# Attention's q/k part writes as separate SyncE steps, one semaphore per operand read back, and a new step table

**Profile.** How to read it: one execution, slowest core, us unless ns; L and a number is a source line. 1 busy time by engine, 2 the same in 40 slices (tenths; PEclk the granted TensorE clock), 3 DMA queues, 4 the chain that set the end, 5 groups by cost and what they waited for, 6 DMA issues and landing times. The chain is left out here.

```text
span 1756.9 us, 39562 instructions
## 1 busy us (share of the span) xinstructions
PE 1571.9 (89%) x12752; PEld 1102.2 (63%) x12752; DVE 1082.6 (62%) x2655; ACT 718.3 (41%) x1538; POOL 463.7 (26%) x963
## 2 busy tenths in 40 slices
PE   1788898999999997999997998938999997999998
PEld 0456565667777764766765666725777775667666
DVE  3566566678888863344434888837888883443442
ACT  1245455445555552121123666612555555121211
POOL 4111121223333311222212333343333320222221
PEclk9699899999999998999998999967999999899999
DMA  5444444433333320000000000003333320000000
GB/s 174 129 124 115 115 113 117 116 92 91 95 90 93 89 60 1 1 1 0 0 0 1 1 1 0 0 16 93 91 95 89 93 85 28 5 9 6 12 6 12
DMA packets 105564, 99.19 MB, mean 56 GB/s; under 512 B 41193, under 2 KB 90089, under 8 KB 105196
## 3 DMA queue, kind: packets, MB, share of 16 engines
q1 hardware_dynamic: 75868, 90.30, 17.9%
q10 hardware_dynamic: 29584, 7.47, 2.0%
HBM read 69.29 MB, written 27.26 MB: 55 GB/s over the span
## 5 line engine op out<-in xcount | busy, mean ns | idle before, releaser
L551 ACT ACTIVATE PR<-bank 128x512 f32<-128x512 f32 x576 | 337.0, 595 | 273.3 <-PE bank L653 134.8
L385 DVE TENSOR_REDUCE NM<-bank 128x2 f32<-128x512 f32 x384 | 256.5, 684 | 52.5 <-PE bank L653 49.9
L649 PE MATMUL bank<-w_c_masks,w_c_identb 128*128 128x256 bf16 x768 | 217.2, 283 | 39.9 <-DMA k_tile<-k_dram 33.4
L1069 PE MATMUL bank<-w_e_w,q_tile 128*128 128x128 f32 x2048 | 245.7, 278 | 0.0
L1056 ACT ACTIVATE q_tile<-bank,w_e_b 128x512 f32<-128x512 f32 x128 | 88.0, 688 | 385.3 <-PE bank L1044 385.3
L1069 PEld LDWEIGHTS bank<-w_e_w,q_tile 128*128 128x128 f32 x2048 | 233.5, 192 | 14.5 <-issue 14.5
L1044 PE MATMUL bank<-HT,w_e_w 128*128 128x512 f32 x512 | 234.0, 606 | 0.0
L1081 DVE TENSOR_TENSOR YE<-bank,OH 128x512 f32<-128x512 f32 x64 | 44.3, 692 | 221.4 <-PE bank L1069 221.4
L1092 POOL TENSOR_TENSOR X<-X,YE 128x512 f32 (+1 forms) x64 | 81.2, 1268 | 373.1 <-DVE YE L1081 373.1
L388 DVE TENSOR_REDUCE NM<-bank 128x4 f32<-128x512 f32 x192 | 132.1, 688 | 65.4 <-PE bank L659 65.3
L717 PE MATMUL bank<-PR,VP 128*32 128x256 f32 (+1 forms) x3072 | 170.0, 341 | 0.0
(11 more groups left out here) (186 smaller groups left out, 2469.0 us busy)
## 6 DMA issues: line engine op xcount, KB each, us to landing
q_tile<-q_dram SPq DMA_DIRECT2D x96, 288.0 KB
k_tile<-k_dram SPq DMA_DIRECT2D x288, 96.0 KB
q_dram<-parts SPq DMA_DIRECT2D x144, 64.0 KB, 2.0
k_dram<-parts SPq DMA_DIRECT2D x144, 64.0 KB, 2.6
a_dram<-QKVG ACTq DMA_DIRECT2D x16, 384.0 KB, 4.6
RT<-a_dram SPq DMA_DIRECT2D x48, 128.0 KB, 2.7
w_e_w<-e_w SPq DMA_DIRECT2D x2, 1024.0 KB, 6.0
out<-X SPq DMA_DIRECT2D x8, 256.0 KB, 2.3
```

What stands on the lines that cost most here:

```text
L385: dve.tensor_reduce(NM[:, b.m, h:h + 3:2, 1], src[:, :].rearrange("p (h k) -> p h k", h=2), AX.X, ALU.max, negate=True).then_inc(S["score_ ...
L551: act.activation(PR[:, u % PR_RING, :], bank[ST_BANK[u % 2]][:, :], ACT.Exp, scale=SCALE).then_inc(S["exps_done"], 1)
L649: pe.matmul(dst[:, :].rearrange("p (h t) -> p h t", h=2)[:, :, full * P:(full + 1) * P], identb[:, :], mask[:, 0:2, :], start=True, stop=F ...
L1069: mm = pe.matmul(dst[:, t * P:(t + 1) * P], HID[e % 2][:, i, t * P:(t + 1) * P], W["e_w2"][:, c * P:(c + 1) * P], start=False, stop=(i == ...
```

**Old kernel.**

- time, median of 3 runs: 1757.23 us (1755.37 to 1761.79)
- the profiled execution's own time: 1758.64 us
- its span in the profile: 1756.9 us
- mean granted TensorE clock: 0.951 of full speed
- PE busy: 1571.9 us (89%)
- VectorE (DVE) busy: 1082.6 us (62%)
- ScalarE (ACT) busy: 718.3 us (41%)
- GpSimd (POOL) busy: 463.7 us (26%)

**Reference program.**

```python
def _L0_attn_a_ref(x, Wqkv, bqkv, Wproj, bproj):
    x_proj = x @ Wqkv + bqkv
    q = x_proj[:, :, :C].reshape(B, n_head, T, hd)
    k = x_proj[:, :, C:2 * C].reshape(B, n_head, T, hd)
    v = x_proj[:, :, 2 * C:].reshape(B, n_head, T, hd)
    att = jnp.einsum('bhtd,bhsd->bhts', q, k) * (1.0 / jnp.sqrt(jnp.float32(hd)))
    att = jnp.where(causal, att, jnp.float32(-jnp.inf))
    att = jax.nn.softmax(att, axis=-1)
    y = jnp.transpose(att @ v, (0, 2, 1, 3)).reshape(B, T, C)
    return y @ Wproj + bproj
...
def mla_attention(x, Wq, Wdkv, Wuk, Wuv, Wo, ln_g, ln_b):
    q = (x @ Wq.T).reshape(b, t, N_HEADS, HEAD_DIM).transpose(0, 2, 1, 3)
    latent = layernorm(x @ Wdkv.T, ln_g, ln_b)
    k = (latent @ Wuk.T).reshape(b, t, N_HEADS, HEAD_DIM).transpose(0, 2, 1, 3)
    v = (latent @ Wuv.T).reshape(b, t, N_HEADS, HEAD_DIM).transpose(0, 2, 1, 3)
    q, k = apply_rope(q), apply_rope(k)
    scores = jnp.einsum('bhqd,bhkd->bhqk', q, k) / np.sqrt(HEAD_DIM)
    attn = jax.nn.softmax(jnp.where(causal, scores, -jnp.inf), axis=-1)
    out = jnp.einsum('bhqk,bhkd->bhqd', attn, v).transpose(0, 2, 1, 3).reshape(b, t, D_MODEL)
    return out @ Wo.T
...
x = x + _L0_attn_a_ref(_layernorm(x), ...)
x = x + _L0_ffn_ref(_layernorm(x), ...)      # attention M, then experts
x = x + _L0_attn_b_ref(_layernorm(x), ...)   # the mixer
x = x + _L0_ffn_ref(_layernorm(x), ...)      # attention M, then experts
```

**Change tried.** Three things. SP's writes of the parts leave the steps split0 and split1 and become steps of their own, parts0 and parts1, with places in the table. The read-back of q, k and v in A has a semaphore for each operand, so that ACT's first part of q waits for q's transfer alone, k's for k's, and GpSimd's ordering of v for v's. And the tables for A and M have new times; the projection of the output goes from 4.0 to 4.5 behind the last step of pv. (EX is now named ST_AT.)

```diff
--- before.py
+++ after.py
@@ -253,7 +253,7 @@
         qk_packed = [[sem(f"qk_packed{i}_{half}") for half in range(2)] for i in range(3)]
         maxrow_landed = [sem(f"maxrow_landed{i}") for i in range(3)]
         a_written = [sem(f"a_written{i}") for i in range(3)]
-        a_loaded = [sem(f"a_loaded{i}") for i in range(3)]
+        a_loaded = [[sem(f"a_loaded{i}_{op}") for op in "qkv"] for i in range(3)]
 
         N_LOADS = len(w)
         EARLY = ("a_w", "a_b", "c_ident", "bias_rows", "c_part", "rows", "c_identb", "c_masks", "a_wo")
@@ -460,7 +460,7 @@
 
         def pool_a_v(pool, b):
 
-            pool.wait_ge(a_loaded[b.m], b.use * 48 + 48)
+            pool.wait_ge(a_loaded[b.m][2], b.use * 16 + 16)
             wait(pool, S["k_ready_a"], b.x)
             settle(pool)
             pool.tensor_copy(VT[:, :].rearrange("p (x g c) -> p x g c", g=G, x=NT),
@@ -527,7 +527,7 @@
         def act_split(act, kind, b, op):
 
             if kind == "A":
-                act.wait_ge(a_loaded[b.m], b.use * 48 + 48)
+                act.wait_ge(a_loaded[b.m][op], b.use * 16 + 16)
             else:
                 act.wait_ge(S["roped_sum"], (b.n - NB) * 2 + op + 1)
             wait(act, parts_written[(b.m + 2) % 3][op], before_done(b, 48))
@@ -771,7 +771,7 @@
             wait(sp, S["k_ready_a"], b.x)
             src = a_dram[b.m].rearrange("h (o d g) t -> o h d (g t)", o=3, g=G)
             for op in range(3):
-                sp.dma_start(RT[:, op, :], src[op]).then_inc(a_loaded[b.m], 16)
+                sp.dma_start(RT[:, op, :], src[op]).then_inc(a_loaded[b.m][op], 16)
 
         def sp_parts(sp, b, op):
 
@@ -799,25 +799,25 @@
                                  src).then_inc(qk_packed[b.m][half], 16)
 
         PHASES = ("st", "y_copy", "max_T", "prelude", "s", "max", "y_turn", "pv", "y", "y_T", "project")
-        PRELUDE = {"M": {"stats": 0, "norm": 3.5, "T": 4.5, "proj": 5.5, "latnorm": 6, "hi0": 7.5, "split0": 7.5,
-                         "latT": 7.5, "pack00": 8.5, "kv": 9.5, "hi1": 10, "split1": 10.5, "pack10": 10.5,
-                         "pack11": 10.5, "pack01": 13, "v": 15},
-                   "A": {"stats": 0, "norm": 2, "T": 4, "proj": 4.5, "a_in": 8.5, "order_v": 10.5, "hi0": 10.5,
-                         "split0": 11, "hi1": 12.5, "pack00": 13.5, "kv": 13.5, "split1": 13.5, "pack01": 13.5,
-                         "pack10": 14.5, "pack11": 14.5, "v": 14.5}}
-        S_AT, EX, PV_LAG = 18, 35, 3
+        PRELUDE = {"M": {"stats": 1, "norm": 3.5, "T": 5, "proj": 6, "latnorm": 7, "hi0": 7, "split0": 8,
+                         "latT": 8.5, "parts0": 9, "kv": 10, "hi1": 10, "pack00": 10.5, "split1": 10.5,
+                         "parts1": 10.5, "pack10": 10.5, "pack11": 11, "v": 14.5, "pack01": 20.5},
+                   "A": {"stats": 0, "norm": 2, "T": 3.5, "proj": 4, "a_in": 6, "order_v": 9.5, "hi0": 10.5,
+                         "split0": 10.5, "parts0": 12, "hi1": 12.5, "split1": 13, "parts1": 13, "pack00": 13.5,
+                         "pack01": 13.5, "pack10": 13.5, "kv": 14, "v": 14.5, "pack11": 15.5}}
+        S_AT, ST_AT, PV_LAG = 18, 35, 3
 
         def batch_steps(kind):
 
             steps = [(tau, "prelude", step, 0) for step, tau in PRELUDE[kind].items()]
             steps += [(S_AT + u, "s", "s", u) for u in range(UNITS)]
-            steps += [(EX + u, "st", "st", u) for u in range(UNITS)]
-            steps += [(EX + PV_LAG + u, "pv", "pv", u) for u in range(UNITS)]
-            last_s, last_pv = S_AT + UNITS - 1, EX + PV_LAG + UNITS - 1
-            steps += [(last_s, "max", "max", 0), (last_s + 2.0, "max_T", "max_T", 0)]
-            steps += [(last_pv + 0.5, "y_copy", "y_copy", 0), (last_pv + 2.0, "y_turn", "y_turn", 0),
-                      (last_pv + 2.0, "y", "y", 0), (last_pv + 3.0, "y_T", "y_T", 0),
-                      (last_pv + 4.0, "project", "project", 0)]
+            steps += [(ST_AT + u, "st", "st", u) for u in range(UNITS)]
+            steps += [(ST_AT + PV_LAG + u, "pv", "pv", u) for u in range(UNITS)]
+            last_s, last_pv = S_AT + UNITS - 1, ST_AT + PV_LAG + UNITS - 1
+            steps += [(last_s, "max", "max", 0), (last_s + 2, "max_T", "max_T", 0)]
+            steps += [(last_pv + 0.5, "y_copy", "y_copy", 0), (last_pv + 2, "y_turn", "y_turn", 0),
+                      (last_pv + 2, "y", "y", 0), (last_pv + 3, "y_T", "y_T", 0),
+                      (last_pv + 4.5, "project", "project", 0)]
             return steps
 
         STEPS = {kind: batch_steps(kind) for kind in "AM"}
@@ -945,7 +945,7 @@
         def sp_part(sp, kind, step, b, u):
             if step == "a_in":
                 sp_a_in(sp, b)
-            elif step in ("split0", "split1"):
+            elif step in ("parts0", "parts1"):
                 sp_parts(sp, b, int(step[-1]))
             elif step[:4] == "pack":
                 sp_pack(sp, b, int(step[4]), int(step[5]))
```

**After the run.** The kernel now needs 0.73% more time.

The changed kernel takes 1773.74 us (median of 6 runs, 1770.93 to 1777.24) against 1760.4 us before (6 runs): ratio 1.0073, 95% interval 1.005 to 1.0096. It is slower; forecast was 1741 us.

A forecast was written before the change was run, and what follows sets the result against it. TensorE was taken as full in M (59.06 of 60.00 us) and held in A by scores waiting on packed k; 1.0 us per A batch over 16 batches, a little from clock, about 1 us lost in M: 1757 - 16 = 1741 us, range 1724 to 1755.

The forecast's parts named there:

- k's parts leave earlier: SP in attention A: with the writes ahead of all packs, hi and mid leave early, only lo is left, about 0.8 us sooner.
- VectorE's move: Attention A: VectorE's split of k moves up half a step, worth perhaps 0.5 us.
- Against this, all packs now follow one another in the queue: SP's queue: counter-effect of putting the writes ahead of all packs; no size given.
- q's hi need not wait for v's read-back: Attention A: split semaphore lets q's first part start about 1 us earlier, though the fixed order hides part of it.
- The projection half a step earlier adds some slack: Output projection: moving it half a step earlier adds some slack; no size given.
- A steadier clock: TensorE clock, 0.89 in the A batches: a little gain expected from a steadier clock, no size given.
- M can gain almost nothing and loses about 1 us: M batches: TensorE already busy 59.06 of 60.00 us, so almost no gain; about 1 us lost to reordering.
- The prediction's way to a slower kernel: M: reordered prelude steps open a 1 us wait in each of 32 batches, A gain halves to 8 us: 1781 us; slower 0.07.

**Why the forecast was wrong.**

The forecast was a gain of 16 us, all of it in attention A; the kernel lost 13 us, 0.73% (1760.4 to 1773.7 us). In the profiled executions, whose spans differ by 15.0 us, attention A and the passage to M lost 5.7 us and the two M layers 7.9 us.

A slot is the time from one batch to the next; hi, mid and lo are the three parts into which q and k are split; a pack is SP's transfer of one half of the heads of q or k from DRAM to the tile that the scores read.

**The main cause.** SP's new order in attention A put k's first-half pack right behind both packs of q, and from its issue to the matmul that waits for it a batch now takes 6.6 us instead of 4.5 us. In attention A the first score unit of a batch needs the first half of k and the first half of q. With SP's writes of k's parts ahead of every pack, both packs of q, 288 KB each, leave in one run just before k's first-half pack, the first of them 2.2 us ahead of it in a slot of the changed kernel. Before, one of the two had left while k's parts were still being made, 4.9 us ahead in a slot of that kernel. With this order on SP alone, every other engine as before, the kernel took 1778.9 us, 25 us above the kernel that has only the separate semaphores (1753.8 us); PE's wait for k in eleven slots was 35.6 us against 25.7, and the slot 22.13 us against 20.70 (three more kernels with the old order in A: waits of 21.9 to 23.9 us, slots of 20.2 to 20.5 us). With k's first-half pack then put ahead of q's second-half pack, and nothing else, it took 1749.7 us. The same exchange in the changed kernel itself took it from 1773.7 to 1742.5 us, PE's wait for k in eleven slots from 24.0 to 3.3 us.

**Step by step.**

- "k's parts leave earlier": right in kind. From q's hi to k's lo the chain lost 0.5 us, as forecast for VectorE's move; from k's lo to k's first pack it lost 0.4 us, where 0.8 us was forecast.
- "Against this, all packs now follow one another in the queue": named, and put at nothing in the sum. This is the step that failed. From k's first pack to the matmul that waited for it the median went from 4.51 to 6.63 us, 2.1 us a batch, more than the three gains together (0.5, 0.4 and 0.3 us). The slot grew by 0.9 us, from 20.36 to 21.26 us. The prediction followed the chain only to the time at which the writes of k are issued; PE waits for the landing of the last of four transfers that share one semaphore (one pack of q and three of k), and so for what stands ahead of them.
- "q's hi need not wait for v's read-back": right. The semaphores alone took the kernel from 1759.7 to 1753.8 us, and ACT's waits for the read-back in eleven slots from 9.4 to 2.0 us.
- "The projection half a step earlier adds some slack": possible, but not shown by itself. With the whole new table for A, which moves the projection, the split and other steps together, the kernel took 1770.8 us, 8 us less than with SP's new order alone. It could not outweigh the 25 us.
- "A steadier clock": the reverse came. Over eleven slots of A the granted clock went from 0.93 to 0.90 of 2.4 GHz, and of the 9.9 us that they grew, 7.5 us show as busy time of the same matmuls. A shorter wait went with a higher clock within each order of the other engines: with the old one 0.89 with SP's order alone (wait 35.6 us) and 0.94 with the half exchanged (8.5 us); with the new one 0.90 in the changed kernel (24.0 us) and 0.98 with the half exchanged (3.3 us).
- "M can gain almost nothing and loses about 1 us": the first half fits (PE's named waits were 2.4 us in eight slots), the second was too small. M's full slots went from 17.57 to 17.79 us at full clock, about 5 us over some 24 full slots of the two layers. By the times at which each batch is done, the first M lost 3.1 us and the second 4.8 us, 2.7 us of these in its first slot (see below). With the new table for M alone, beside the old table for A, the kernel took 1766.1 us, 12 us above the semaphores alone, part of it in the passage from A to M, where the two tables mix; beside the new A it added only 3 us (1770.8 to 1773.7), since the passage, 78.6 us for four batches with A's new table alone, became 74.2 us with both new.

The prediction's way to a slower kernel, a new wait of 1 us in each M batch beside a halved gain in A (1781 us), did not come, though the time lies near it: A lost instead of gaining, and the named waits of PE in eight M slots are 2.4 us before (for the normed latent and x) and 2.7 us after (for normed x), and what grew is busy time, 138.06 to 139.51 us for the same matmuls. So a wait does not account for M's loss.

The pieces are not additive: -6 us (semaphores), +25 (SP's order in A), -8 (other engines in A, with the passage to M) and +3 (M beside the new A) follow one on another to 1773.7 us; M's +12 us holds only beside the old A.

**The write of `a_dram`.** Its median landing went from 4.6 to 6.6 us (ACT's queue, 384 KB). The Trainium skill, "DMA: Bandwidth & Descriptors", section "Issuing engines are not separate DMA queues", says that transfers started by different engines run on the same 16 DMA engines and interleave; the later landing beside SP's run of packs agrees. But it is not what cost the time: in the changed kernel with k's first half ahead it still lands after 6.4 us, and that kernel took 1742.5 us. There ACT's waits for the read-back behind it came back, 16.4 us in eleven slots against 0.4 us in the changed kernel, so it may be what holds that faster kernel next; no run tests this.

**What stays open.** The exchange was not run in the kernel before, or with the semaphores alone, where q's second-half pack also stands ahead of k's first. So the 25 us are the price of SP's order, but how much of the 29 and 31 us is this price given back, and how much could have been had without the change, is not known; with the old tables, SP's new order and the exchange together took 1749.7 us (1744.8 to 1753.1), which the spread does not part clearly from the 1753.8 us (1747.1 to 1760.9) of the semaphores alone. Of the 29 us that the exchange gave with the old tables, SP's own time to issue one pack (0.83 us) and the transit of its 288 KB were not told apart. In M, with PE alone in the new order the kernel took 1773.9 us, and with PE alone left in the old order 1784.9 us; both pure tables are better (1753.8 us old, 1766.1 us new). In the second of these PE waits 5.4 us for normed x in eight slots, which is more than half of what its slots lost. Which step of M's new order makes the same matmuls take 0.2 us more per batch was not found. The 2.7 us at the first slot of the second M came at a granted clock of 0.68, against 1.00 before, and M's table does not decide them: that slot took 16.1 us at 1.00 with M's new table alone, and 19.8 us at 0.65 with M's old table and k's first half ahead in A. What sets the clock there is open.

**What to carry to other kernels.**

When a step is taken out of the way of a chain, follow the chain to the landing that the consumer waits for, and list what the queue now holds ahead of it: a transfer that used to leave earlier may come to stand directly in front of the critical one. Issue by first use: both operands of the first half, and only then the second halves; here that one exchange took 31 us off, and turned a loss of 13 us into a gain of 1.1% on the kernel before. When one table orders several engines, time an order that PE alone keeps or changes before relying on it: in M both such mixtures were worse than either table. And time the passage between two stages with the same pair of tables that will run.

**What the runs showed that I had not expected.**

- A transfer takes SP's time as well as the queue's: one 288 KB pack holds SP for 0.83 us, and two in a row for 2.05 us in the slot read, with k's critical pack behind them. The Trainium skill, "DMA: Bandwidth & Descriptors", section "Anatomy of one DMA — SWDGE (gpsimd) path", puts the sequencer's dispatch at about 50 ns for a transfer issued from GpSimd. No run here times an issue from GpSimd. For SP, the issuer here, the recorded 0.83 us of one pack is the figure to plan with.
- In M, PE is busy 98% of each slot at full clock, and still the engines' orders move the busy time of the same matmuls: 17.26 us a slot before, 17.44 in the changed kernel, and 17.6 with PE alone in the new order or PE alone in the old one. "PE is saturated" bounds what better operands can give, but not what a new order can take.
- In A, busy time falls with the wait, but not by the wait alone. With the old order of the engines other than SP, PE's wait for k over eleven slots of 35.6 us (SP's new order), 25.7 us (the semaphores alone) and 8.5 us (k's first half ahead) went with 207.70, 201.51 and 199.33 us of busy time for the same matmuls, at granted clocks of 0.89, 0.91 and 0.94. With the new order, waits of 24.0 us (the changed kernel) and 3.3 us (with k's first half ahead) went with 207.69 and 194.42 us, at 0.90 and 0.98. At about the same wait, 25.7 and 24.0 us, the busy time differs by 6 us, and no run tells why.
